# An expert stage that follows the stream at once, with its general path behind the last tile

## The chip, the cores and the metric

The kernel runs on one core of a Trainium2 chip. The metric is the time of one execution in microseconds on the device. Three runs of the kernel before took 480.69, 482.43 and 482.07 us, median 482.07.

## The reference

One layer of a graph network, followed by a mixture of eight experts of which two are chosen for each row. x is 4096 x 128, adj is 4096 x 4096 with mostly zeros. Cut to what matters:

```python
h = layernorm(x)
filt = tanh(adj * adj) * (adj > 0)
new_adj = filt with only the 350 largest values of each row kept
feat = relu(new_adj @ (tanh(h @ W_proj + b_proj) @ W_gcn) + b_gcn)
x = x + feat
xn = layernorm(x)
gate = xn @ Wg.T + bg;  top-2 experts per row, softmax over the two scores
out = x + sum over the two experts e:  p_e * (relu(xn @ W1[e].T + b1[e]) @ W2[e].T + b2[e])
```

The choice of the 350 largest only matters for rows with more than 350 positive entries. All others need no selection at all.

## The kernel before, in words

**The stream.** adj comes in 64 chunks of 512 target rows x 512 neighbours (1 MB each), eight chunks to a block of 512 rows, through four buffers (abuf). ScalarE squares each chunk and takes the tanh into tbuf, TensorE (PE) multiplies it with the projected features into PSUM (line 1320), and VectorE (DVE) counts the positive entries of each row: it adds 0/1 marks over the eight chunks of a block (mark_positive, lines 827 and 830, with two folds, 833 and 835). PE sums the marks over the partitions (block_counts, line 1331), DVE copies the counts out (counts_out).

**The routing.** Beside the stream each finished block is routed in steps spread over the chunks by the table START and the constants AT_...: features turned back and added to x, normalised, transposed, multiplied with the gate, the two best experts chosen (choose, choose_second), the rows' places within their expert found by PE (places, lines 1297 to 1304), the places turned into row numbers (assign). Then GpSimd (POOL) scatters the rows with their metadata to the DRAM tensor routed_rows (xs): eight indirect DMAs per block (scatter, line 592). The blocks go in the order of the list ORDER, counted from 0; "block 6" and "block 7" below are the last two of that count. Block 6 is routed at the stream's end and block 7 beside the expert tiles.

**The expert tiles.** The rows of an expert lie together, in tiles of 256 rows. There are always 39 tiles. The first 17 (N1) are full tiles that the first six blocks are sure to give; a table of their rows (first_r) and experts (first_e) is written by first_tiles on DVE before the stream ends. The tables of the rest (tile_ri, tile_ei) come from last_tiles, behind block 7. Part tiles are filled up by eight pad writes (pad_rows, line 436). For each tile SP issues a transposing DMA of the rows (xhl, in the memory of abuf's buffer 0, a ring of eight) and a small DMA of the metadata (xmeta). PE does layer 1 (lines 1427 to 1429), ScalarE the relu (relu_h), DVE the rounding rest (cut_h, line 1033), PE layer 2 (lines 1436 to 1449), ScalarE scales the result into ysb (y_out, a ring of eight), and POOL stores it with two indirect DMAs (store_tile, line 612) to the DRAM tensor expert_rows (ys). Behind store 5 POOL issues the scatter of block 7 (LAST_SCATTER). PE works on layer 1 of the next tile ahead of layer 2 of the present one. Tiles and stores are counted from 0.

**The general path.** Up to four rows of the first block with more than 350 positive entries are mended in the stream. If there are more, or others, all is mended and routed again. flag_rows and decide_redo compute redo_i from the counts of all blocks, and every engine reads it (read_redo) and jumps over the body of the general path where it is 0, as it is for these inputs. In the kernel before this stands between the stream and the tiles: the last block's counts are taken at the head of the last chunk, and PE totals the flags in the middle of it (line 1319).

**What a tile load waits for before.** SP's own queue order is: 64 chunk loads, the read of the decision, then all chunks squared and marked, the scatters of the first six blocks, the first table. From the ninth tile on it also waits for the store of the tile eight back, because xhl, xmeta and ysb go round together. Each tile's row number is read into a register by itself (line 440).

**The ending.** When all stores have landed, SP reloads expert_rows (line 473), DVE adds the two contributions of each row, ScalarE issues the output.

Of the kernel before, what the change touches and what calls it, by code (L numbers as in the profile page):

```python
# [14 lines left out]
def gnn_moe_layer(nc, x, adj_tiles, adj_rows, w_proj, b_proj, w_gcn, b_gcn,  # L15
# [33 lines left out]
    PADS = 12  # L49
# [18 lines left out]
    FFN = NCH + 1  # L68
    END = START[-1] + AT_ASSIGN + 1
# [7 lines left out]
    with ctx:  # L77
# [31 lines left out]
        xmeta = a_flat[:, 2048:2048 + NX * 4].rearrange("p (n s w) -> p n s w", n=NX, s=2)  # L109
# [5 lines left out]

        ident = sb("ident", [P, P])
# [118 lines left out]
        ps_flag = bank[7][:, 16:18]  # L235
# [3 lines left out]
        ps_y = bank[4][:, 0:2 * D]  # L239

# [66 lines left out]
        class RouteSems:  # L307

            def __init__(self, v):
                self.r1 = sem("s_r1" + v)  # L310
                self.x2 = sem("s_x2" + v)
                self.st = sem("s_st" + v)
# [85 lines left out]
        def _(sp):  # L398
# [18 lines left out]

            redo = read_redo(sp)
            with sp.If(redo > 0):
                sp.wait_ge(routed.xn, NB - 1)  # L420
# [7 lines left out]
                sp.wait_ge(rerouted.scat[0], NB // 2 * Q * 16)  # L428
                sp.wait_ge(rerouted.scat[1], (NB // 2 - 1) * Q * 16)
                sp.wait_ge(s_first, 2)  # L430

            def pad_rows():
                sp.wait_ge(s_padr, 1)
                for e in range(E):
                    row = sp.value_load(pad_i[0:1, e:e + 1], min_val=0, max_val=E * RS - TS)
                    sp.dma_start(xs[bass.ds(row, TS), :].rearrange("(p s) w -> p s w", p=P), pad[:, :, :]
                                 ).then_inc(s_pads, 16)

            def load_tile(t, u, table_r=tile_ri):
                row = sp.value_load(table_r[0:1, bass.ds(t, 1)], min_val=0, max_val=E * RS)  # L440
                sp.dma_start(xhl[:, u, :, :], xs[bass.ds(row, TS), 0:D].bitcast(fp16), transpose=True  # L441
                             ).then_inc(s_xl[u], 16)
                sp.dma_start(xmeta[:, u, :, :], xs[bass.ds(row, TS), D:ROW].rearrange("(s p) w -> p s w", p=P)
                             ).then_inc(s_xl[u], 16)

            sp.wait_ge(s_sq, NCH)
            sp.wait_ge(s_raw, NCH)
            for i in range(2):
                sp.wait_ge(routed.scat[i], SIX // 2 * Q * 16)
            sp.wait_ge(s_first, 1)  # L450
            sp.sem_inc(s_spare, 1)
# [1051 lines left out]
```

## Time and profile before

| | |
|---|---|
| median of three runs | 482.07 us (480.69 to 482.43) |
| profiled execution, its own time | 480.28 us |
| its span, first to last instruction | 478.5 us |
| PE, DVE, ACT, POOL busy | 84%, 77%, 71%, 43% of the span |
| PE, last placement matmuls to first expert matmul | 325.33 to 331.32 us |
| expert tiles, first layer-1 matmul to end of last store | 331.32 to 457.91 us |
| granted TensorE clock, mean of the span | 0.953 |

The profile is one execution. Busy shares are averages over stages with different limits, so they don't say what bounds any one stage; for that the timelines of the engines are read beside each other, where a row shows the start, the duration, the line and, in brackets, how long the engine was idle before it and what it waited for. SPq is SP's queue of DMA issues; its durations are those of the issue, not of the transfer.

### The profile page before, as it was taken

The page shows a single profiled execution, that of the slowest core. Times are in us where ns is not written, and L with a number is a line of the kernel's source. Part 1 is how long each engine was busy: PE and PEld are TensorE (multiplying, and loading weights), DVE is VectorE, ACT ScalarE, POOL GpSimd, SP SyncE. Part 2 cuts the span into 40 slices and gives each one's busy share as a digit, 9 for nine tenths or more (in the row PEclk, how much of TensorE's full clock was granted, in tenths as well). Part 3 has the DMA queues.
Part 4 walks back from the last instruction along what each step waited for, and adds up shares of the span by engine and source line. Part 5 has one row for each costly group of instructions (what it writes and reads, how often), then busy time and mean ns, then how long its engine had stood idle before and what let it go on. Part 6 is the DMA issues. An engine that isn't in the chain of part 4 may idle for free.

```text
span 478.5 us, 8180 instructions
## 1 busy us (share of the span) xinstructions
PE 401.3 (84%) x2456; PEld 244.4 (51%) x2456; DVE 366.4 (77%) x959; ACT 339.3 (71%) x345; POOL 205.6 (43%) x266
## 2 busy tenths in 40 slices
PE   0899989999798598999998799684898889999800
PEld 0455534444343244554454244333798779998800
DVE  5999987989999999967999999992787334444326
ACT  1789998799979589489997969831456556666500
POOL 2049860000007204502802658505467777776720
PEclk9999999999899889999999989888999999999965
DMA  7839986787467566765774859604545545444159
GB/s 233 308 129 361 373 289 231 257 285 279 125 231 242 198 216 230 264 255 180 298 278 173 298 188 320 211 3 66 88 85 151 108 100 95 81 96 89 36 192 334
DMA packets 57071, 95.41 MB, mean 199 GB/s; under 512 B 36740, under 2 KB 44088, under 8 KB 48832
## 3 DMA queue, kind: packets, MB, share of 16 engines
q1 hardware_dynamic: 45840, 79.80, 50.8%
q0 software_dynamic: 6048, 12.72, 8.9%
q10 hardware_dynamic: 5136, 2.30, 1.7%
q8 instruction: 25, 0.41, 0.3%
q14 instruction: 22, 0.18, 0.1%
HBM read 77.90 MB, written 12.67 MB: 189 GB/s over the span
## 4 chain that ended last, share of the span: by engine, by line
DVE 46%; PE 19%; issue 13%; DMA 7%; POOL 6%; ACT 4%; SPq 3%; ACTq 1%; DVEq 0%; POOLq 0%
DVE marks L830 17%; PE bank L1320 4%; POOL expert_rows L612 3%; ACT tbuf L1064 3%; DVE rowbf L679 2%; DMA tbuf<-expert_rows 2%; PE bank L1427 2%; PE bank L1448 2%; PE bank L1447 2%; PE bank L1449 2%; PE bank L1429 2%; PE bank L1428 2%; DMA abuf<-routed_rows 2%; PE bank L1264 1%; SPq L441 1%
## 5 line engine op out<-in xcount | busy, mean ns | idle before, releaser
L1320 PE MATMUL bank<-tbuf,g_sb 128*128 128x512 f32 x512 | 239.5, 616 | 1.4 <-ACT g_sb L1084 0.7
L592 POOL DMA_INDIRECT routed_rows<-aug,slots x64 | 88.0, 1375 | 156.0 <-DVE base L808 138.3
L1320 PEld LDWEIGHTS bank<-tbuf,g_sb 128*128 128x128 f32 x512 | 96.7, 197 | 112.0 <-issue 104.8
L830 DVE SCALAR_TENSOR_TENSOR marks<-abuf,marks 128x2048 bf16<-128x2048 int32 x56 | 129.5, 2312 | 1.2
L1064 ACT ACTIVATE tbuf<-abuf 128x2048 f32<-128x2048 f32 x64 | 121.5, 1898 | 6.5 <-PE bank L1320 2.6
L1068 ACT ACTIVATE tbuf<-tbuf 128x2048 f32<-128x2048 f32 x64 | 122.3, 1911 | 2.0
L1033 DVE SCALAR_TENSOR_TENSOR tbuf<-bank,tbuf 128x512 f16<-128x512 f32 x78 | 50.3, 686 | 58.2 <-ACT tbuf L1183 57.3
L612 POOL DMA_INDIRECT expert_rows<-abuf x78 | 76.7, 983 | 34.1 <-issue 22.1
L1183 ACT ACTIVATE tbuf<-bank 128x512 f16<-128x512 f32 x78 | 46.1, 596 | 19.7 <-PE bank L1429 16.2
L1447 PE MATMUL bank<-w2h,tbuf 128*128 x312 | 54.5, 219 | 2.7 <-DVE tbuf L1033 2.7
L1449 PE MATMUL bank<-w2h,tbuf 128*128 x312 | 54.3, 219 | 0.0
L1448 PE MATMUL bank<-w2l,tbuf 128*128 x312 | 54.3, 219 | 0.0
L1427 PE MATMUL bank<-abuf,w1h 128*128 128x256 f16 x156 | 43.1, 276 | 11.3 <-DMA abuf<-routed_rows 9.4
L1189 ACT ACTIVATE abuf<-bank,abuf 128x128 f32<-128x128 f32 x78 | 24.4, 363 | 36.7 <-PE bank L1449 35.0
L1429 PE MATMUL bank<-abuf,w1l 128*128 128x256 f16 x156 | 43.1, 276 | 0.0
L1428 PE MATMUL bank<-abuf,w1h 128*128 128x256 f16 x156 | 43.1, 276 | 0.0
L1447 PEld LDWEIGHTS bank<-w2h,tbuf 128*128 128x128 f16 x312 | 30.5, 98 | 3.7 <-issue 3.2
L1448 PEld LDWEIGHTS bank<-w2l,tbuf 128*128 128x128 f16 x312 | 30.5, 98 | 0.6
L1449 PEld LDWEIGHTS bank<-w2h,tbuf 128*128 128x128 f16 x312 | 30.5, 98 | 0.0
L501 POOL DMA_DIRECT2D wstage<-in_w x16 | 9.5, 593 | 42.8 <-DVE aug L636 24.9
L1210 PE MATMUL bank<-ident,nrm 128*128 128x128 f32 x40 | 7.8, 328 | 18.3 <-DVE nrm L636 10.0
L1427 PEld LDWEIGHTS bank<-abuf,w1h 128*128 x156 | 15.5, 99 | 14.1 <-issue 12.5
(216 smaller groups left out, 435.3 us busy)
## 6 DMA issues: line engine op xcount, KB each, us to landing
abuf<-in_adj_tiles SPq DMA_DIRECT2D x64, 1024.0 KB, 5.3
wstage<-in_w POOLq DMA_DIRECT2D x16, 256.0 KB, 5.4
tbuf<-expert_rows SPq DMA_DIRECT2D x8, 512.0 KB, 6.7
out<-xres ACTq DMA_DIRECT2D x8, 256.0 KB, 6.3
expert_rows<-abuf POOLq DMA_INDIRECT x78, 2.8
routed_rows<-pad SPq DMA_DIRECT2D x9, 130.0 KB
routed_rows<-aug,slots POOLq DMA_INDIRECT x64
abuf<-routed_rows SPq DMA_TRANSPOSE x39
```

The source lines that it names most:

```text
L592: pool.indirect_dma_start(xs, bass.IndirectOffsetOnAxis(ap=slots[:, i % 2, k * SUB + cc:k * SUB + cc + 1], axis=0), aug[:, i % 2, k, cc, : ...
L612: pool.indirect_dma_start(ys, bass.IndirectOffsetOnAxis(ap=xmeta[:, u, s, 0:1].bitcast(i32), axis=0), ysb[:, u, s, :], None, bounds_check= ...
L830: dve.scalar_tensor_tensor(mark, bits_in, 1.0, mark, ALU.min, ALU.add).then_inc(s_raw, 1)
L1064: act.activation(tbuf[:, n % NBUF, :, :], abuf[:, n % NBUF, :, :], ACT.Square).then_inc(s_sq, 1)
L1068: act.activation(tbuf[:, n % NBUF, :, :], tbuf[:, n % NBUF, :, :], ACT.Tanh).then_inc(s_t, 1)
L1320: last = pe.matmul(ps_feat[ib % 2][:, :], g_sb[:, c, :], tbuf[:, buf, cc, :], start=(c == 0), stop=(c == C - 1))
L1427: pe.matmul(dst, hi, xhl[:, u, 0, :], start=True, stop=False)
L1428: pe.matmul(dst, hi, xhl[:, u, 1, :], start=False, stop=False)
L1429: last = pe.matmul(dst, lo, xhl[:, u, 0, :], start=False, stop=True)
L1447: pe.matmul(dst, hs, hi, start=False, stop=False, skip_group_check=True)
L1448: pe.matmul(dst, hs, lo, start=False, stop=False, skip_group_check=True)
L1449: last = pe.matmul(dst, ls, hi, start=False, stop=(hb == HB - 1), skip_group_check=True)
```

## The change

It has four parts.

1. SP's tile loads no longer stand behind the decision, and the first eight wait for the chunks up to number 60 (NCH - NBUF + 1 = 61 squared and marked), no longer for all 64. The row numbers are read into registers up to eight at a time.
2. The last block's counts, the flags and the decision move into the tiles (COUNT = 2): PE counts ahead of layer 1 of tile 3, into bank 6, and totals the flags ahead of layer 1 of tile 4; DVE copies and flags behind cut_h of tile 2 and decides behind cut_h of tile 3. The marks of each chunk keep their own step.
3. The general path stands behind the last tile on every engine, and has its own run of all blocks and all tiles.
4. Rings: xmeta has a place for each of the 39 tiles; a tile's load waits for layer 1 of the tile eight back (s_h), and y_out waits for the store of the tile eight back (s_sc). The pad writes stand behind tile 14's load, not tile 12's.

The core of the diff; the general path's body, repeated for its own tiles, is left out:

```diff
-    PADS = 12
+    PADS = 14
...
+    COUNT = 2
...
-        xmeta = a_flat[:, 2048:2048 + NX * 4].rearrange("p (n s w) -> p n s w", n=NX, s=2)
+        xmeta = sb("xmeta", [P, NT, 2, 2])
...
+        def counts_of(ib):
+            return bank[6][:, 192:192 + SUB] if ib == NB - 1 else ps_cnt[ib % 2][:, 0:SUB]
...
+            def next_tiles(table_r, first, t0, t1):
+                rows = tile_rows(table_r, t0 - first, t1 - t0)
+                for t in range(t0, t1):
+                    row = rows[t - t0]
+                    if t >= NX:
+                        sp.wait_ge(s_h, (t - NX + 1) * 2)
+                    sp.dma_start(xhl[:, t % NX, :, :], xs[bass.ds(row, TS), 0:D].bitcast(fp16), transpose=True
+                                 ).then_inc(s_xl[t % NX], 16)
+                    sp.dma_start(xmeta[:, t % NT, :, :], xs[bass.ds(row, TS), D:ROW].rearrange("(s p) w -> p s w", p=P)
+                                 ).then_inc(s_xl[t % NX], 16)
...
+            sp.wait_ge(s_sq, NCH - NBUF + 1)
+            sp.wait_ge(s_raw, NCH - NBUF + 1)
+            for i in range(2):
+                sp.wait_ge(routed.scat[i], SIX // 2 * Q * 16)
+            sp.wait_ge(s_first, 1)
+            sp.sem_inc(s_spare, 1)
+            next_tiles(first_r, 0, 0, NX)
+            next_tiles(first_r, 0, NX, PADS + 1)
+            pad_rows(0)
+            next_tiles(first_r, 0, PADS + 1, N1)
+            last_loads(0, routed)
+
             redo = read_redo(sp)
             with sp.If(redo > 0):
...
-            sp.wait_ge(s_sq, NCH)
-            sp.wait_ge(s_raw, NCH)
...
-            for t in range(N1):
-                if t >= NX:
-                    sp.wait_ge(s_sc[t % NX], t // NX * 32)
-                load_tile(t, t % NX, first_r)
-                if t == PADS:
-                    pad_rows()
...
-                for m in range(NCH):
-                    if n == (m if m < NCH - 2 else m - 1):
-                        mark_positive(m)
-                if n == NCH - 1:
-                    counts_out(NB - 1)
-                    flag_rows()
+                if n < NCH:
+                    mark_positive(n)
...
+            for t in range(NT):
+                cut_h(t, t % 2)
+                ready_steps(FFN + t)
+                route_steps(FFN + t)
+                if t == COUNT:
+                    counts_out(NB - 1)
+                    flag_rows()
+                if t == COUNT + 1:
                     decide_redo()
+                if FFN + t == END:
+                    last_tiles()
...
+            def y_out(t, u):
+                if t >= NX:
+                    act.wait_ge(s_sc[u], t // NX * 32)
+                act.wait_ge(s_y, t + 1)
...
-                    if n == NCH - 1 and cc == CK // 2:
-                        pe.wait_ge(s_flagged, 1)
-                        pe.matmul(ps_flag, ones_bf[:, :], flagged[:, :], start=True, stop=True).then_inc(s_nflags, 1)
...
-                if n == NCH - 1:
-                    block_counts(NB - 1)
...
+            def beside_tile(t):
                 route_steps(FFN + t)
+                if t == COUNT:
+                    block_counts(NB - 1)
+                if t == COUNT + 1:
+                    total_flagged()
...
+            pe.wait_ge(s_cnt, NB - 1)
+            expert_tiles(0, beside_tile)
+
+            redo = read_redo(pe)
+            with pe.If(redo > 0):
```

How the instructions move, at three places. First SP, around the first tile's loads; the rows of before begin where the general path's body ends. Before:

```order
L426 REGISTER_ALU
L426 COMPARE_AND_BRANCH
L419 UNCONDITIONAL_BRANCH [waits s_first,s_scat1_again,s_scat0_again]
L440 TENSOR_LOAD first_r [waits s_scat1,s_first,s_scat0,s_sq,s_raw]
L440 ISA x2
L441 ISA
L441 DMA_TRANSPOSE abuf<-routed_rows 128x2x256
L443 ISA
L443 DMA abuf<-routed_rows 128x2x2
```

Now, from the last chunk loads on:

```order
L414 DMA abuf<-in_adj_tiles 128x2048 [waits s_raw,s_sq] x60
L418 DMA routed_rows<-pad 128x2x130 [waits s_padb]
L423 TENSOR_LOAD first_r [waits s_scat1,s_first,s_scat0,s_sq,s_raw]
L433 ISA
L433 DMA_TRANSPOSE abuf<-routed_rows 128x2x256
L435 ISA
L435 DMA xmeta<-routed_rows 128x2x2
```

The read of the decision and the body no longer stand ahead of the tiles; the waits are on the same semaphores, with lower values for s_sq and s_raw, and one register load serves eight tiles.

Second DVE at the stream's end; scores, m, hit, pick and oh belong to the choice of experts for block 6. Before:

```order
L830 SCALAR_TENSOR_TENSOR marks<-abuf,marks 128x2048 [waits s_raw,s_a2]
L830 SCALAR_TENSOR_TENSOR marks<-abuf,marks 128x2048 [waits s_raw,s_a3]
L833 TENSOR_TENSOR marks<-marks 128x1024 [waits s_raw]
L835 TENSOR_TENSOR marks<-marks 128x512 [waits s_ind]
L773 TENSOR_TENSOR scores<-bank,gate_b 128x32 [waits s_r3]
L726 TENSOR_REDUCE m<-scores 128x4 [waits s_r4,s_score]
L727 TENSOR_TENSOR hit<-scores,m 128x32 [waits s_dve]
L728 TENSOR_TENSOR hit<-hit,eidx 128x32 [waits s_dve]
L729 TENSOR_REDUCE pick<-hit 128x4 [waits s_dve]
```

Now, from the middle of that choice on:

```order
L754 TENSOR_REDUCE m<-masked 128x4 [waits s_dve]
L755 TENSOR_TENSOR hit<-masked,m 128x32 [waits s_dve]
L756 TENSOR_TENSOR hit<-hit,eidx 128x32 [waits s_dve]
L757 TENSOR_REDUCE pick<-hit 128x4 [waits s_dve]
L758 TENSOR_TENSOR oh<-eidx,pick 128x32 [waits s_dve]
L811 TENSOR_TENSOR ex<-m 128x4
L856 SCALAR_TENSOR_TENSOR marks<-abuf,marks 128x2048 [waits s_raw,s_a3]
L859 TENSOR_TENSOR marks<-marks 128x1024 [waits s_raw]
L861 TENSOR_TENSOR marks<-marks 128x512 [waits s_ind]
L817 COPY aug<-dest 128x4 x2
L819 TENSOR_SCALAR p<-ex 128x4 [waits s_ex]
```

The marks of chunk 63 (buffer a3) and their folds stood ahead of the choice of experts and now stand behind it.

Third PE, between layer 2 of tile 2 and layer 1 of tile 4; ident,nrm are the transposes of block 7's normalised rows. Before:

```order
L1448 MATMUL bank<-w2l,tbuf 128x128
L1449 MATMUL bank<-w2h,tbuf 128x128
L1210 MATMUL bank<-ident,nrm 128x128 [waits s_xt,s_xn]
L1210 MATMUL bank<-ident,nrm 128x128 x3
L1427 ISA [waits s_hs,s_xl4]
L1427 MATMUL bank<-abuf,w1h 128x256
L1428 MATMUL bank<-abuf,w1h 128x256
```

Now:

```order
L1459 MATMUL bank<-w2l,tbuf 128x128
L1460 MATMUL bank<-w2h,tbuf 128x128
L1243 MATMUL bank<-ident,nrm 128x128 [waits s_xt,s_xn]
L1243 MATMUL bank<-ident,nrm 128x128 x3
L1369 MATMUL bank<-flagged,ones_bf 128x2 [waits s_flagged]
L1438 ISA [waits s_hs,s_xl4]
L1438 MATMUL bank<-abuf,w1h 128x256
L1439 MATMUL bank<-abuf,w1h 128x256
```

The flags' total, which stood in the last chunk, is now in front of layer 1 of tile 4, with its wait for DVE's flags.

## Rows read from the trace of the kernel before

**Rows 1.** the page, its first line

```profile
span 478.5 us, 8180 instructions
```

**Rows 2.** timeline of PE, stream's end (start, us, ..., [idle before <-releaser])

```profile
309.52 5.78 PE L1320 MATMUL bank<-tbuf,g_sb 128*128 128x512 f32 x8
...
315.95 3.68 PE L1320 MATMUL bank<-tbuf,g_sb 128*128 128x512 f32 x8
...
323.50 0.18 PE L1319 MATMUL bank<-flagged,ones_bf 128*128 128x2 bf16 x1 [1.29 <-DVE flagged L865]
...
323.53 1.96 PE L1320 MATMUL bank<-tbuf,g_sb 128*128 128x512 f32 x4
...
325.33 0.19 PE L1297 MATMUL bank<-oh,before 128*128 128x64 bf16 x1
...
331.32 0.39 PE L1427 MATMUL bank<-abuf,w1h 128*128 128x256 f16 x1 [5.44 <-DMA abuf<-routed_rows]
...
335.95 0.28 PE L1427 MATMUL bank<-abuf,w1h 128*128 128x256 f16 x1 [1.24 <-DMA abuf<-routed_rows]
...
337.27 0.27 PE L1436 MATMUL bank<-b_hl,ones_h 128*128 x1
```

**Rows 3.** timeline of SP's queue, tile loads and pads

```profile
326.29 1.69 SPq L441 DMA_TRANSPOSE abuf<-routed_rows  x1
...
362.65 8.29 SPq L436 DMA_DIRECT2D routed_rows<-pad  x8
...
384.41 1.21 SPq L441 DMA_TRANSPOSE abuf<-routed_rows  x1
```

**Rows 4.** timeline of DVE, the stream's end

```profile
308.47 2.29 DVE L830 SCALAR_TENSOR_TENSOR marks<-abuf,marks 128x2048 bf16<-128x2048 int32 x1
...
311.74 7.08 DVE L830 SCALAR_TENSOR_TENSOR marks<-abuf,marks 128x2048 bf16<-128x2048 int32 x3
...
319.92 0.18 DVE L773 TENSOR_TENSOR scores<-bank,gate_b 128x32 f32<-128x32 f32 x1
...
322.56 0.15 DVE L815 COPY count<-bank 128x4 f32<-128x4 f32 x1
...
325.92 0.22 DVE L802 TENSOR_TENSOR place<-bank,base 128x64 f32<-128x64 f32 x1 [0.80 <-PE bank L1304]
```

**Rows 5.** timeline of PE, in the tiles

```profile
345.77 0.66 PE L1210 MATMUL bank<-ident,nrm 128*128 128x128 f32 x4
...
376.40 0.28 PE L1427 MATMUL bank<-abuf,w1h 128*128 128x256 f16 x1 [2.05 <-DMA abuf<-routed_rows]
...
389.73 0.28 PE L1427 MATMUL bank<-abuf,w1h 128*128 128x256 f16 x1 [1.31 <-issue]
...
404.85 0.27 PE L1436 MATMUL bank<-b_hl,ones_h 128*128 x1
...
407.61 0.27 PE L1436 MATMUL bank<-b_hl,ones_h 128*128 x1
```

**Rows 6.** the page's groups (xcount | busy, mean ns | idle before)

```profile
L592 POOL DMA_INDIRECT routed_rows<-aug,slots x64 | 88.0, 1375 | 156.0 <-DVE base L808 138.3
...
L612 POOL DMA_INDIRECT expert_rows<-abuf x78 | 76.7, 983 | 34.1 <-issue 22.1
```

**Rows 7.** timeline of POOL, scatters (L592) and stores (L612)

```profile
327.00 0.97 POOL L592 DMA_INDIRECT routed_rows<-aug,slots  x1 [19.53 <-DVE base L808]
...
358.36 0.98 POOL L612 DMA_INDIRECT expert_rows<-abuf  x1 [0.30 <-issue]
...
369.94 1.00 POOL L612 DMA_INDIRECT expert_rows<-abuf  x1 [0.30 <-issue]
...
456.93 0.98 POOL L612 DMA_INDIRECT expert_rows<-abuf  x1 [0.30 <-issue]
```

**Rows 8.** timeline of DVE, in the tiles

```profile
343.38 1.28 DVE L1033 SCALAR_TENSOR_TENSOR tbuf<-bank,tbuf 128x512 f16<-128x512 f32 x2
...
346.28 0.69 DVE L768 TENSOR_TENSOR aug<-nrm,aug 128x508 f16<-128x508 f32 x1
```

More of the change, by code:

```diff
@@ new lines, in pad_rows, with last_loads @@
+            def pad_rows(run):
+                sp.wait_ge(s_padr, run + 1)
+                sp.sem_inc(s_spare, 1)
+                for e in range(E):
+                    row = sp.value_load(pad_i[0:1, e:e + 1], min_val=0, max_val=E * RS - TS)
+                    sp.dma_start(xs[bass.ds(row, TS), :].rearrange("(p s) w -> p s w", p=P), pad[:, :, :]
+                                 ).then_inc(s_pads, 16)
+            def last_loads(run, rs):
+                sp.wait_ge(s_pads, 16 * ((run + 1) * E + 1))
+                for i in range(2):
+                    sp.wait_ge(rs.scat[i], NB // 2 * Q * 16)
+                sp.wait_ge(s_tab, run + 1)
+                sp.sem_inc(s_spare, 1)
+                for t in range(N1, NT, NX):
+                    next_tiles(tile_ri, run * NT, run * NT + t, run * NT + min(t + NX, NT))
@@ L427, in _ @@
                     fetch_rows(sp, general, r)
-                sp.wait_ge(rerouted.scat[0], NB // 2 * Q * 16)
-                sp.wait_ge(rerouted.scat[1], (NB // 2 - 1) * Q * 16)
+                for i in range(2):
+                    sp.wait_ge(rerouted.scat[i], NB // 2 * Q * 16)
+                pad_rows(1)
+                sp.wait_ge(s_pads, 16 * (2 * E + 1))
                 sp.wait_ge(s_first, 2)
[L432 to L437, printed above, removed]
@@ L602, in _ @@
                     scatter(i - 1, routed)
-            redo = read_redo(pool)
-            with pool.If(redo > 0):
-                for i in range(NB - 1):
-                    scatter(i, rerouted)
             def store_tile(t, u):
@@ L619, in _ @@
                     scatter(NB - 1, routed)
+            redo = read_redo(pool)
+            with pool.If(redo > 0):
+                for u in range(NX):
+                    pool.wait_ge(s_sc[u], ((NT - 1 - u) // NX + 1) * 32)
+                for i in range(NB):
+                    scatter(i, rerouted)
+                for t in range(NT, 2 * NT):
+                    store_tile(t, t % NX)
         @block.vector
@@ L954, in _ @@
                     split_bias()
[L955 removed]
+                if NK <= n < NCH and n % NK == OUT + 1:
                     counts_out(n // NK - 1)
@@ L1198, in _ @@
             y_out(NT - 1, (NT - 1) % NX)
+            redo = read_redo(act)
+            with act.If(redo > 0):
+                rounds = read_rounds(act)
+                with act.Fori(0, rounds) as r:
+                    tanh_rows(general, r)
+                    features_out(general, r)
+                    relu_rows(general, r)
+                for i in range(NB):
+                    copy_norm(i, rerouted)
+                    exp_diff(i, rerouted)
+                for t in range(NT, 2 * NT):
+                    relu_h(t, t % 2)
+                    if t > NT:
+                        y_out(t - 1, (t - 1) % NX)
+                y_out(2 * NT - 1, (2 * NT - 1) % NX)
             for g in range(NK):
```

190 lines of the change are left out of this document (87 added, 103 removed).

## The prediction

> **What bounds the kernel now.** I read the page first, then the chain of waits, then the timelines of PE, DVE, SP and POOL from 305 us on. The 478.5 us of the span [rows 1] fall into a stream over 64 chunks (to about 325 us), a gap, 39 expert tiles (to 457.9 us) and an ending. The stream up to chunk 60 is not touched by the change. The reader should look at four things.
>
> First the gap. PE's last placement matmul of the stream starts at 325.33, and it sits idle 5.44 us until the first expert tile at 331.32; the releaser is the load of that tile [rows 2]. SP issued it at 326.29 [rows 3], because it waits for the whole stream and then for the decision on the general path, which stands behind the counting of the last block. The second tile waits 1.24 us for its load too, so layer 2 of tile 0 starts only at 337.27 [rows 2].
>
> Second, DVE at the stream's end: three chunks of marks in a row until 318.82, then the routing of block 6 from 319.92, then counts and flags from 322.56 [rows 4]. PE stands 1.29 us inside the last chunk for those flags [rows 2].
>
> Third, the tiles. PE alone does one in 2.76 us (404.85 to 407.61) [rows 5]. POOL stores a tile with two indirect DMAs of 983 ns [rows 6], 0.30 us apart: 2.57 us. So once POOL lags, it can catch up only 0.19 us a tile. It lags after the last block's scatter: store of tile 5 ends at 359.34, eight scatters follow, and stores resume at 369.94 [rows 7]. From there 66 instructions of 1.283 us are 84.7 us, while 88.0 us pass until 457.91: 3.3 us of idle, made by waits of PE: 2.05 us for the load of a tile behind the eight pad writes (362.65, 8.29 us on SP's queue), and others [rows 3, 5, 7].
>
> Fourth, the ending: 478.5 - 457.91 = 20.6 us from POOL's last store to the end (reload, adds, output) [rows 1, 7], which the change leaves as it is.
>
> **The change, part by part.**
>
> *SP follows the stream.* The first eight tile loads now need only the squares and marks of chunk 60 (buffer 0, which they overwrite), the scatters of the first six blocks and the first table. The mark of chunk 60 ends at 310.76 [rows 4]. So tile 0 is issued near 311.5 instead of 326.29, about 15 us earlier. A load took 5.0 us from issue to use (326.29 to 331.32) [rows 2, 3], so it is there by 317. Eight rows come in one register load, so at under 2 us a tile the eighth lands by 332. Loads stop being a bound at the start. What is late next is PE's own chain.
>
> *DVE and PE at the stream's end.* DVE now chooses the experts of block 6 ahead of the last chunk's marks: chunk 62's marks end near 316.4 (311.74 plus two thirds of 7.08), the choosing takes 319.92 to 322.56, 2.6 us, so the one-hots stand at 319.0 and the marks end at 322.5. PE starts chunk 63 right behind chunk 62, at 315.95 + 3.68 = 319.63, with no counts or flags in it; its second half took 323.53 to 325.33 = 1.8 us, the whole thus 3.6, to 323.25. The placement takes 0.6 us (325.33 to 325.92) [rows 2, 4]: 323.85. DVE's assignment, POOL's scatter of block 6 (327.00 before) then start 2.1 us earlier, at 324.9 [rows 4, 7].
>
> *First tile.* Loading eight expert numbers into PE's registers costs between 0 (hidden by PE's queue) and 1.31 us (the "issue" wait at 389.73, where PE does the same) [rows 5]. I take the upper end, since the queue runs dry there: first layer 1 at 325.15. Then layer 1 1.32 us (335.95 to 337.27), transposes 0.66 us (345.77), layer 1 again 1.32 [rows 2, 5]: layer 2 of tile 0 at 328.45, 8.8 us earlier than 337.27. Bounds: 7.0 (a later and slow start) to 10.1 (registers hidden).
>
> The clock at this point: the chunk at 309.52 took 5.78 us, the one at 315.95 took 3.68, and tile 0 of before, behind 5.44 us of idle, had 0.39 us matmuls against 0.28 us at 335.95; but the half chunk behind the 1.29 us wait took 1.96, the pace of the 2.4 GHz level, where 0.39 us belongs to 1.2 GHz [rows 2]. The wait that I forecast is 1.3 us, so I count tile 0 as fast. The Trainium skill ("TensorE: Matmul & The Clock Gate", section "What's actually happening") says that the throttled clock is the default and that activity releases it. By that rule any gap ahead of the tiles puts the first tile's start in doubt; were its layer 1 slow, the sum would shrink by 1.3 us, and by the rows above by nothing.
>
> *Counts and flags inside the tiles.* The last block's counting matmuls stand ahead of layer 1 of tile 3 and cost 0.2 us. The flags' matmul stands behind the transposes of block 7, ahead of layer 1 of tile 4, and waits for DVE, which has normalise, the cut of the rows and now counts and flags between cut_h of tile 2 and of tile 3. From the end of cut_h (343.38 + 1.28) to the end of the cut (346.28 + 0.69) are 2.3 us [rows 8]; counts and flags add 0.94 (322.56 to 323.50) [rows 2, 4]: the flags are there 3.25 us behind that cut_h. PE's transposes ended 1.77 us behind it (345.77 + 0.66) [rows 5]. So PE waits 1.5 us more at layer 1 of tile 4. Queued behind are layer 1 and 2 and all that follows. The price lies between 0.9 (only cut_h pushed back) and 3.25 (nothing hides it); I take 1.6.
>
> *POOL.* Scatter of block 6 runs from 324.9 to 335.1, which delays the first two stores, but not the sixth: its own pace would put the end of store 5 at 335.1 + 6 x 2.57 = 350.5, PE's at 359.34 - 8.8 + 1.6 = 352.1 [rows 7]. The scatter of block 7 and the gaps take 10.6 us (359.34 to 369.94): stores resume at 362.7. PE's waits of before are mostly gone (next paragraph), so POOL works without idle: 362.7 + 84.7 - 0.3 = 447.1.
>
> *Rings and pads.* Pads stand two tiles later in the queue, and a tile's buffer is free when layer 1 has read it, not when its store has landed. The pads start by 355.5 at the latest (362.65 - 8.8 + 1.6) and last 8.3 us; tile 15 is then issued near 364.5 and lands at 369.5, against a need near 371 (328.45 + 14 x 2.76 + some 4 us of waits). Tile 17 waits for all scatters (about 364) and goes out near 368, not at 384.41 [rows 3]; need near 377. So the 2.05 us at 376.40 goes, and the cover that is left is 1.5 us or more. The store of eight tiles back is now waited for by ScalarE; POOL lags by 3 to 4 tiles, so this is hidden. If POOL lagged by eight, PE would run at POOL's pace, not slower.
>
> *PE's side.* It ends 8.8 - 1.6 + 2.05 = 9.25 us earlier, with some 0.7 us of its last stretch hidden behind POOL before, so it would let POOL end near 448.0.
>
> *The general path behind the last tile.* Every engine reads the decision and jumps over its body after its own last tile; SP, DVE and ACT are through with theirs before POOL's last stores. I cost it at nothing. The cover is POOL's lag; without it the price is 0 to 2.8 us (from the flags' matmul at 323.50 to SP's first load at 326.29 lay the decision, two register loads and a jump) [rows 2, 3].
>
> **Sum.** POOL ends between 447.1 (its own pace) and 448.0 (PE's); I take 447.6, 10.3 us earlier: -8.8 start, +1.6 flags, -3.1 idle of POOL. The profiled execution took 480.28 us (span 478.5 and 1.8 around it), so 470.0 on its scale. The median of the three runs, 482.07, stands 1.8 above it; on that scale 471.8.
>
> **Rivals.**
>
> A. *PE's chain loses more.* Slow first tile, registers and flags at their upper ends, the expert loads at tiles 16 and 32 in the open: PE, not POOL, sets the end. For it: POOL's margin over PE is under 1 us. Against it: no row shows more than the ends above. Gain 6 to 8 us: 474 to 476, 475 in the middle.
>
> B. *The head start is not taken.* PE still starts near 331.3 because something else releases it (features of the last block, the placement, the register loads). Then only the wait for the second tile, the slow first one and POOL's idle go: layer 2 of tile 0 at 331.32 + 3.3 = 334.6, -2.7 + 1.6 - 3.1 = -4.2: 477.9. Against it: every other wait of PE is over by 323.9.
>
> C. *Slower: POOL's scatters and stores cost what scatters cost in the mean.* A scatter takes 1375 ns in the mean of all 64, the stream's among them, against 983 ns of a store [rows 6]. Between 324.9 and the end POOL has 94 instructions (16 scatters, 78 stores). At 1.283 us they are 120.6 us; from 1.41 us on each (133 us) nothing is gained, and at 1375 + 300 ns they are 157 us, to 482: 24 us slower, 506. For it: 16 scatters and the first stores now lie closer to DVE's work. Against it: scatters and stores beside the tiles took 0.97 to 1.00 us [rows 7], with DVE's cut_h running.
> The Trainium skill ("SBUF — State Buffer", section "SBUF: two separate sides") tells why the stream's are longer: while DVE holds the port pair that both share, GpSimd cannot write descriptors. By that rule the price depends on which DVE operations run beside, and the tile stage's rows speak for the low one.
>
> **How the numbers follow.** Forecast (gain 8.5 to 12.2, where 12.2 is POOL without any idle from 324.9 on): 0.60. A: 0.23. B, or other losses of 5 us and more: 0.12, two thirds of it still faster. C and its like: 0.04. More than 12.2: 0.01. What a measurement can tell from no change is 0.5%, 2.4 us. Faster: 0.60 + 0.23 + 0.08 + 0.01 = 0.92; within: 0.04; slower: 0.04. The range takes in POOL's floor with the scatter of the runs (467.5) and B in part (477.5).
>
> **What would show it.** Right: SP's first tile load near 311; PE's first layer 1 near 325 with 0.27 us matmuls and no wait for a load after it; a wait for the flags of 1 to 2 us ahead of tile 4; POOL without idle from the scatter of block 7 to its end near 447. Wrong: a wait of PE for a load anywhere in the tiles, ScalarE waiting for a store, POOL's instructions over 1.0 us, or more than 20.6 us behind the last store.

## The result

The changed kernel takes 470.06 us (median of 10 runs, 469.29 to 472.47); the kernel before took 483.0 beside it (median of 10, 480.69 to 484.73). The ratio is 0.9738 [0.9715, 0.9761], some 12.7 us by the ratio. The forecast was 471.8, 10.3 less than the 482.07 of the three runs it started from. The time is inside the forecast, but it is a sum in which several terms missed and offset each other.

The profiled execution took 471.8 us (span 470.0); a second one (experiment 1) 469.1 (span 467.3). The kernel before has 480.28 (span 478.5) and, in its second profile, 485.29 (span 482.9). Up to chunk 60 the stream is untouched code, but it runs up to 3 us earlier or later from one execution to the next. To compare stages I count from one fixed event, the four transposes of block 6 ahead of the last three chunks, here in the two profiles of the kernel before (line 1210) and then of the changed one (line 1243):

```profile
308.62 1.12 PE L1210 MATMUL bank<-ident,nrm 128*128 128x128 f32 x4 [3.91 <-DVE nrm L754]
```

```profile
310.44 1.11 PE L1210 MATMUL bank<-ident,nrm 128*128 128x128 f32 x4 [3.91 <-DVE nrm L754]
```

```profile
309.98 1.11 PE L1243 MATMUL bank<-ident,nrm 128*128 128x128 f32 x4 [3.92 <-DVE nrm L780]
```

```profile
308.25 1.11 PE L1243 MATMUL bank<-ident,nrm 128*128 128x128 f32 x4 [3.92 <-DVE nrm L780]
```

PE of the changed kernel, first profile (start, duration, engine, line, operation, and in brackets the idle time before it with its releaser):

```profile
317.41 7.11 PE L1350 MATMUL bank<-tbuf,g_sb 128*128 128x512 f32 x16
...
324.36 0.19 PE L1330 MATMUL bank<-oh,before 128*128 128x64 bf16 x1
...
324.77 0.27 PE L1438 MATMUL bank<-abuf,w1h 128*128 128x256 f16 x1
...
327.82 0.27 PE L1447 MATMUL bank<-b_hl,ones_h 128*128 x1
...
338.39 0.18 PE L1369 MATMUL bank<-flagged,ones_bf 128*128 128x2 bf16 x1 [1.40 <-DVE flagged L891]
```

These answer to [rows 2]. The last two chunks run back to back; the first layer 1 (L1438) follows the placement with no bracket, so no idle, at 0.27 us a matmul. Layer 2 of tile 0 (L1447) starts 17.84 us behind the transposes, against 337.27 - 308.62 = 28.65 before: 10.8 us earlier. In the second profile of the kernel before it starts 27.36 us behind them, so the gain is 9.5 us against that one. The granted clock is 1.00 of full speed (the 2.4 GHz level) in tile 0 (324.77 to 327.80), where no idle precedes it, and was 0.50 (1.2 GHz) in tile 0 before (331.30 to 334.00), behind 5.44 us of idle. The 1.40 us for the flags is the only new wait of PE.

SP's queue, against [rows 3]: first tile load, pads, tile 17, reload of the outputs.

```profile
313.98 1.32 SPq L433 DMA_TRANSPOSE abuf<-routed_rows  x1
...
352.60 8.22 SPq L443 DMA_DIRECT2D routed_rows<-pad  x8
...
368.21 1.20 SPq L433 DMA_TRANSPOSE abuf<-routed_rows  x1
...
450.20 4.04 SPq L498 DMA_DIRECT2D tbuf<-expert_rows  x8
```

GpSimd, against [rows 7]: first scatter of block 6, first store, first scatter of block 7, first store behind it, last store.

```profile
326.03 0.96 POOL L617 DMA_INDIRECT routed_rows<-aug,slots  x1 [17.18 <-DVE base L834]
...
336.21 1.00 POOL L631 DMA_INDIRECT expert_rows<-abuf,xmeta  x1 [0.30 <-issue]
...
351.91 0.98 POOL L617 DMA_INDIRECT routed_rows<-aug,slots  x1 [0.30 <-issue]
...
362.21 1.00 POOL L631 DMA_INDIRECT expert_rows<-abuf,xmeta  x1 [0.30 <-ACT abuf L1206]
...
446.18 0.98 POOL L631 DMA_INDIRECT expert_rows<-abuf,xmeta  x1 [0.30 <-issue]
```

From 326.03 to 447.16 GpSimd has 94 instructions in 121.1 us, one per 1.29 us with its gap of 0.30 us. In the kernel before the same 94 took 130.9 us (327.00 to 457.91), of which some 10 us were idle beyond these gaps. So GpSimd is now the bound from its scatter of block 6 on, not only from block 7.

### The profile page after: what moved, and what is told of

It reads as the page before. It is cut to its first block, busy times and chain, and to the rows that moved or that the text cites. A ratio compares the mean times of both kernels' runs of the same rounds, so it can differ in the third digit from the quotient of the medians.

```text
span 470.0 us, 8103 instructions
## 1 busy us (share of the span) xinstructions
PE 399.9 (85%) x2456; PEld 244.1 (52%) x2456; DVE 366.8 (78%) x959; ACT 339.9 (72%) x345; POOL 205.8 (44%) x266
## 4 chain that ended last, share of the span: by engine, by line
DVE 47%; PE 28%; issue 10%; DMA 5%; ACT 4%; POOL 3%; ACTq 1%; SPq 1%; DVEq 0%; POOLq 0%
DVE marks L856 16%; PE bank L1350 8%; PE bank L1438 3%; ACT tbuf L1091 3%; PE bank L1440 3%; PE bank L1439 3%; PE bank L1458 3%; PE bank L1459 3%; PE bank L1460 3%; DMA tbuf<-expert_rows 2%; DVE rowbf L707 2%; POOL expert_rows L631 2%; PE bank L1297 2%; DVE nrm L780 1%; DMA wstage<-in_w 1%
## 5 line engine op out<-in xcount | busy, mean ns | idle before, releaser
L631 POOL DMA_INDIRECT expert_rows<-abuf,xmeta x78 | 76.8, 985 | 24.1 <-issue 21.7
L1206 ACT ACTIVATE abuf<-bank,xmeta 128x128 f32<-128x128 f32 x78 | 24.5, 365 | 38.7 <-PE bank L1460 36.5
L1438 PE MATMUL bank<-abuf,w1h 128*128 128x256 f16 x156 | 42.5, 273 | 1.9 <-issue 1.8
L1439 PE MATMUL bank<-abuf,w1h 128*128 128x256 f16 x156 | 42.5, 272 | 0.0
L1438 PEld LDWEIGHTS bank<-abuf,w1h 128*128 x156 | 15.3, 98 | 3.8 <-issue 2.4
```

Of the source, the lines that this page charges most:

```text
L631: pool.indirect_dma_start(ys, bass.IndirectOffsetOnAxis(ap=xmeta[:, t % NT, s, 0:1].bitcast(i32), axis=0), ysb[:, u, s, :], None, bounds_c ...
L1438: pe.matmul(dst, hi, xhl[:, u, 0, :], start=True, stop=False)
L1439: pe.matmul(dst, hi, xhl[:, u, 1, :], start=False, stop=False)
```

## The experiments

Ratios are to the kernel before, run beside each. Medians that lie under 1 us apart are not told apart by these runs.

**1. The changed kernel again** (after_again, no edit).

> The changed kernel once more, for a second profile of it. In its first profile GpSimd's last store is issued at 446.18 and ends at 447.16, but the first reload of the outputs on SyncE starts only at 450.20; the tail from 447.16 to the end of the span is 22.8 us, against 20.6 us from GpSimd's end in the kernel before. Theory: the longer tail is a matter of the one execution (the landing of the last store's DMA), and a second profile has 20.3 to 21.3 us of tail and a span nearer 467.5 to 468.5. Rival: something in the change makes the last store land later, and the tail is 22.5 to 23 us again. Either way the median is 470 us, within 0.5 us of the changed kernel's.

469.99 us, ratio 0.9708 [0.9672, 0.9745]. GpSimd's last store goes out at 444.18, the reload at 448.03; from GpSimd's end (445.16) to the end of the span are 22.1 us. The theory said 20.3 to 21.3, the rival 22.5 to 23. It is neither, but nearer to the rival, so most of the longer tail is not a matter of the one execution.

**2. Which of the loads' wait and the decision's place held the first tile?** Two runs, each with one half. late_loads is the changed kernel with the loads behind the whole stream:

```
-            sp.wait_ge(s_sq, NCH - NBUF + 1)
-            sp.wait_ge(s_raw, NCH - NBUF + 1)
+            sp.wait_ge(s_sq, NCH)
+            sp.wait_ge(s_raw, NCH)
```

> The changed kernel, except that SyncE again waits for the squares and marks of all 64 chunks instead of 61 before the first tile load. The mark of chunk 63 ends at 322.6 in the changed kernel's profile, against 312.13 for that of chunk 60, so the first load moves from 314.0 to some 324.5 and lands about 4 us later. Theory: the head start of the loads is worth its full effect up to the scatter of block 7, because GpSimd's stores are back to back behind it: layer 1 of tile 0 would start at some 329.5 instead of 324.8, the decision's place in the program stays as it is, the first stores wait for data, and the time is 474.5 to 476 us (+4.5 to +6). Rival: GpSimd's scatter of block 6 (it ends at 336.2) sets when stores start, the tiles come in time for it, and the time is 470 to 471 us (0 to +1).

474.89 us, ratio 0.9817 [0.9775, 0.9859]: +4.9, as the theory said, by a milder first step than it gave. The first load goes out at 321.83, and PE waits 2.92 us for it:

```profile
326.15 0.28 PE L1438 MATMUL bank<-abuf,w1h 128*128 128x256 f16 x1 [2.92 <-DMA xmeta<-routed_rows]
```

That is 3.1 us later than in experiment 1 (323.05), not 4.7. GpSimd then runs dry twice while PE fills up, which the rival excluded:

```profile
344.62 0.98 POOL L631 DMA_INDIRECT expert_rows<-abuf,xmeta  x1 [2.62 <-ACT abuf L1206]
...
348.24 0.98 POOL L631 DMA_INDIRECT expert_rows<-abuf,xmeta  x1 [1.35 <-ACT abuf L1206]
```

loads_only is the kernel before with the first eight loads sent early, and the decision still in the stream (xmeta has a tile of its own there, which the lines below leave out):

```
...
+            sp.wait_ge(s_sq, NCH - NBUF + 1)
+            sp.wait_ge(s_raw, NCH - NBUF + 1)
...
+            for t in range(NX):
+                load_tile(t, t, first_r)
+
             redo = read_redo(sp)
...
-            for t in range(N1):
+            for t in range(NX, N1):
```

> The kernel before, except that the first eight tile loads are issued when chunk 60 is marked (the values beside a tile's rows get a tile of their own in SBUF for this), ahead of SyncE's reading of the decision. The decision stays in the stream, loads from tile 8 on wait for stores as before, the pads stay behind tile 12. The general path is left as it stands and is not made ready for loads that went out before it; it is not taken with these inputs. Theory: GpSimd starts at 327.0 as before but loses the early idle of 3.48, 1.94, 1.14 and 1.35 us (6.7 us beyond the issue gaps of 0.30), keeps the later idle of 3.3 us: 6 to 7 us less than the kernel before, 476 to 477 us. Rival: without the new ring the stores that come earlier turn into a longer wait for loads behind the scatter of block 7, as in the run with the store wait: 480 to 482.5 us.

480.83 us, ratio 0.9905 [0.9869, 0.994]: the rival's time, but hardly for the rival's reason. SP does wait for stores now, 13.0 us in six waits against 0.6 us before, yet PE's waits for loads behind the scatter of block 7 sum to 3.45 us, between the 2.70 and the 4.84 of the two profiles of the kernel before. The gain is missing at the start already. The first load is out at 312.71, and yet PE starts 21.9 us behind the transposes (309.35 here), against 22.7 and 22.4 before:

```profile
312.71 1.32 SPq L420 DMA_TRANSPOSE abuf<-routed_rows  x1
```

```profile
331.28 0.28 PE L1437 MATMUL bank<-abuf,w1h 128*128 128x256 f16 x1 [4.66 <-issue]
```

The releaser is no longer a DMA; PE waits for nothing that has a semaphore. What its own queue did there are two rows of the view by line (line, operation, count, duration min/median/max in ns, first and last start):

```profile
L367 PEldq SEQ_ASSERT  x1: 28/28/28, 326.2 to 326.2; - x1
```

```profile
L359 PEldq TENSOR_LOAD <-first_e x3: 309/603/670, 330.4 to 382.8; - x3
```

The decision is in a register by 326.2; the next thing on PE's queue, the load of the expert numbers, starts at 330.4. In the program only the jump over the general path and three semaphore waits stand between the two, and in the changed kernel PE is past the same waits by 323.8. So the 4.2 us are put down to the jump. In the kernel before the two rows are

```profile
L367 PEldq SEQ_ASSERT  x1: 24/24/24, 325.4 to 325.4; - x1
...
L359 PEldq TENSOR_LOAD <-first_e x3: 310/600/615, 329.1 to 383.9; - x3
```

3.7 us apart, and 4.1 us in its second profile (327.3 to 331.4). In loads_only PE's first matmul comes 0.9 us behind the start of that register load. By that, as an estimate, PE would have been ready at 330.0 in the kernel before and at 332.3 in its second profile, 1.3 and 0.5 us ahead of the tile. The bracket [5.44 <-DMA] of [rows 2] named the one that ended last of two chains that ended 1.3 and 0.5 us apart. Counted from the transposes, layer 1 of tile 0 starts at 22.7 and 22.4 us in the kernel before, at 21.9 with the loads alone early, at 18.0 in late_loads, where the jump is gone and the loads are late (and the placement starts 2.1 us earlier by part 2 of the change), and at 14.8 in both profiles of the changed kernel. The Trainium skill ("Advanced Engine Details and Errata", "Control Flow Timing") puts a compare-and-branch at about 108 ns. This trace does not agree: the stretch that holds PE's jump is more than thirty times as long, and the measurement decides.

**3. The rings.** store_ring is the changed kernel with the old condition for a load, ring_pads12 the same with the old place of the pads too, and ring_only is the kernel before with the new condition.

```
-                        sp.wait_ge(s_h, (t - NX + 1) * 2)
+                        sp.wait_ge(s_sc[t % NX], t // NX * 32)
```

> The changed kernel, except that a tile's load into a ring place waits, as in the kernel before, for the store of the tile eight back instead of layer 1 of it on TensorE; the rings themselves stay apart. Stores rest between 351.6 and 362.2 (GpSimd scatters block 7 there), so in this kernel tile 14's load waits for a store behind the scatter, the pads (sent at 352.6 in the changed kernel) are issued behind it, and tiles 15 to 17 later still. Theory: TensorE waits for loads as in the kernel before and GpSimd runs dry at a second place: 476 to 480 us (+6 to +10), with a DMA wait on TensorE at layer 1 of tiles 15 to 18. Rival: GpSimd's instructions are so much the bound that TensorE makes the delay good: 470 to 471 us (0 to +1).

481.62 us, ratio 0.9968 [0.9937, 0.9999]: +11.6, more than the theory, nearly the whole gain. The pads go out at 367.93 instead of 352.60, since tile 14's load ahead of them waits for a store behind the scatter of block 7, and PE pays for it:

```profile
380.25 0.39 PE L1438 MATMUL bank<-abuf,w1h 128*128 128x256 f16 x1 [7.18 <-DMA xmeta<-routed_rows]
```

ring_pads12 has one more line:

```
-    PADS = 14
+    PADS = 12
```

> The changed kernel with its whole part 4 undone for the loads: they wait for the store eight tiles back, and the pads are issued behind tile 12 as in the kernel before, not behind tile 14. The run with the store wait and 14 pads took 481.62 us, nearly the time of the kernel before; TensorE waited 7.18 us for the load of tile 15, since the pads went out at 367.93. Theory: it was the pads' place that cost this, because behind tile 14 they stand behind a wait for a store that lies behind the scatter of block 7; with tile 12 they start near 352 to 354, tile 13 near 362, and TensorE waits 0 to 3 us: 471 to 474 us. Rival: the wait for stores costs it wherever the pads stand, since GpSimd is the bound and each load then follows a store: 478 to 482 us.

473.65 us, ratio 0.9789 [0.9738, 0.9841]: the theory's time, and a longer wait than its 0 to 3 us. The pads start at 353.80, yet the tile behind them is late:

```profile
367.86 0.39 PE L1438 MATMUL bank<-abuf,w1h 128*128 128x256 f16 x1 [4.38 <-DMA xmeta<-routed_rows]
```

So the new ring with its pads is worth 3.6 us beside the head start, and 8 of the 11.6 us were the combination of pads behind tile 14 with the old wait. The core of ring_only, in which xmeta has a place for each tile:

```
...
             def load_tile(t, u, table_r=tile_ri):
+                if t >= NX:
+                    sp.wait_ge(s_h, (t - NX + 1) * 2)
...
-                if t >= NX:
-                    sp.wait_ge(s_sc[t % NX], t // NX * 32)
                 load_tile(t, t % NX, first_r)
...
             def y_out(t, u):
+                if t >= NX:
+                    act.wait_ge(s_sc[u], t // NX * 32)
```

> The kernel before, except that a tile's load waits for layer 1 of the tile eight back instead of its store (with the values beside a tile's rows in a tile of their own, and ScalarE waiting for that store ahead of y_out). Loads still start behind the stream and the decision, the pads stay behind tile 12. Theory: only GpSimd's idle behind the scatter of block 7 goes, 3.3 us: 479.5 to 480.5 us. Rival: the ring is the larger part of the change, as the 11.6 us suggest that the store wait cost when it was put back: 474 to 476 us.

483.97 us, ratio 1.0003 [0.9978, 1.0027]. Both expectations fell: the ring alone is worth nothing. GpSimd has the same 10.3 us of idle. The traces show why: in the kernel before the old condition hardly held a load. SP's waits for stores ahead of its loads sum to 0.6 us in its first profile, and its second shows none. It sends one load every 2.6 to 2.7 us, each with its own register read, and the pads go out at 362.65 with the old condition and at 362.63 with the new one. In the changed kernel, which reads the rows eight at a time, loads that wait for nothing follow each other in 1.95 us; no run undoes that reading by eights alone.

**4. Counts and flags in the stream** (flags_in_stream): part 2 undone alone.

```
...
-                if n < NCH:
-                    mark_positive(n)
+                for m in range(NCH):
+                    if n == (m if m < NCH - 2 else m - 1):
+                        mark_positive(m)
+                if n == NCH - 1:
+                    counts_out(NB - 1)
+                    flag_rows()
...
```

The lines left out move PE's counting, its total of the flags and the decision back in the same way.

> The changed kernel, except that the last block's counts, the flags and the decision stand where they stood in the kernel before, in the last chunk's step of the stream (with VectorE's marks of the last two chunks a chunk early and the placement of blocks 6 and 7 behind them); the decision is still read only behind the last tile. It undoes part 2 of the change alone. Theory: GpSimd is the bound from the scatter of block 6 on, so what counts is that this scatter starts later again, by the 2.1 us that the forecast gave to the placement: 472 to 472.5 us (+2.0 to +2.5). Rival: TensorE's chain decides, and loses 2.0 us of work from the stream's end but saves the 1.40 us that layer 1 of tile 4 waits for the flags: 470.5 us (+0.6).

470.9 us, ratio 0.972 [0.9683, 0.9756]: +0.9, nearer to the rival's 470.5 than to the theory's 472 to 472.5; four runs from 470.44 to 472.43 don't settle it. The trace speaks for the theory as far as GpSimd goes. Its transposes stand at 310.13 and its scatter starts at

```profile
328.51 0.97 POOL L617 DMA_INDIRECT routed_rows<-aug,slots  x1 [19.52 <-DVE base L834]
```

which is 18.4 us behind them, against 16.05 in the changed kernel: 2.3 later. GpSimd's end, 139.3 behind the transposes, is 2.1 to 2.4 later than in the two profiles of the changed kernel. What came back is in the tail: 21.2 us from GpSimd's end, not 22.1 to 22.8.

**5. How near are GpSimd and PE to each other?** Two more edits and both together: COUNT = 10 instead of 2 (flags_late), and block 6 a step earlier (early_scatter):

```
                         choose_second(i, b, routed)
+                        if i == SIX:
+                            probabilities(i, b, routed)
+                            assign(i, routed)
...
-                    if n == START[i] + AT_PLACE:
+                    if n == START[i] + AT_PLACE - (i == SIX):
```

> The changed kernel, with the counts and flags in the step of tile 10 instead of tile 2, and with block 6 a step earlier: its probabilities and its assignment right behind its second choice on VectorE, ahead of the marks of chunk 63, and its placement matmuls one chunk earlier on TensorE. GpSimd works without idle from the scatter of block 6 on and ends 0.5 us behind TensorE's side, so either edit alone can give at most about that. Theory: the scatter starts some 3.3 us earlier (the marks of chunk 63 with their two sums are 3.4 us), TensorE's side gains the 1.4 us of the flags' wait, and the smaller of both counts: 1.9 us less, 468 us. Rival: with the scatter earlier GpSimd is through with it before the first tiles are ready, and the gain is under 0.5 us: 469.5 to 470 us.

468.35 us, ratio 0.9672 [0.9632, 0.9712], the theory's time. This is the lowest median of all kernels here, by 1.6 us against the changed kernel as repeated in experiment 1, but the intervals of the ratios overlap.

> The changed kernel, with the counts and flags in the step of tile 10 instead of tile 2, which is one half of the run called both (468.35 us). TensorE's wait for the flags, 1.40 us at layer 1 of tile 4, should go or shrink. Theory: GpSimd without idle is the bound from the scatter of block 6 on, so nothing comes of it: 469.6 to 470.2 us (0 to -0.4). Rival: TensorE sets the end of the tiles, and its 1.4 us are the gain of both: 468.4 to 468.8 us.

468.64 us, ratio 0.9681 [0.9645, 0.9718]: the rival's time.

> The changed kernel, with block 6 a step earlier alone (its probabilities and assignment ahead of the marks of chunk 63, its placement a chunk earlier), the other half of the run called both. There the scatter started 3.34 us earlier, but its first instruction took 2.89 us instead of 0.97, and GpSimd ended 1.2 us earlier. In the changed kernel TensorE's side is through 0.8 us ahead of the last tile's stores (443.44 + 0.63 against 444.88). Theory: GpSimd is the bound and this half gives what it can until TensorE's side is reached, 0.8 to 1.2 us: 468.8 to 469.3 us. Rival: without the flags' wait gone TensorE's side decides at once, and the gain is under 0.3 us: 469.7 to 470.2 us.

469.06 us, ratio 0.9692 [0.9655, 0.973]: the theory's time.

By their times the halves can't be told from each other or from both. The traces say a little more: GpSimd's end, counted from the transposes, is 137.2 and 136.9 us in the changed kernel, 136.8 with the flags late, 136.7 with the early scatter, 135.7 with both. In pool_no_path (experiment 6), where nothing ahead of the last store differs from the changed kernel, it is 136.6. So a half alone gives no more than the spread of one kernel, and both give 0.8 to 1.5 us. With the flags late, GpSimd has no idle from the scatter of block 6 on, just as with PE's 1.40 us in place. That is the theory's mechanism in spite of the rival's time, of which some may be the tail (21.6 us in this profile, 22.1 and 22.8 in those of the changed kernel). In the run with the early scatter alone the scatter starts 3.5 us earlier, its first instruction takes back 1.9, and GpSimd has a wait again, which the run with the flags late as well does not have:

```profile
323.15 2.89 POOL L617 DMA_INDIRECT routed_rows<-aug,slots  x1 [13.77 <-DVE base L834]
...
346.90 0.98 POOL L631 DMA_INDIRECT expert_rows<-abuf,xmeta  x1 [1.35 <-ACT abuf L1209]
```

The first of these rows is the other finding. Beside it DVE, in the same run, marks chunk 63:

```profile
322.91 2.29 DVE L856 SCALAR_TENSOR_TENSOR marks<-abuf,marks 128x2048 bf16<-128x2048 int32 x1
```

The scatter, 0.97 us elsewhere, ends 0.84 us behind the mark (326.04 against 325.20), and 0.12 us behind the fold that follows the mark at once (L859, 325.23 to 325.92). In the run with both edits the same two distances are 0.85 and 0.12 us. The Trainium skill ("SBUF — State Buffer", "SBUF: two separate sides") says that a VectorE operation with two SBUF inputs, as the mark and the fold have, holds the port pair that it shares with GpSimd for the whole instruction against a GpSimd operation that reads SBUF, and that the other blocks fully. This trace agrees.

**6. Why the last store lands later** (pool_no_path): the general path is left out on GpSimd, so that neither the decision's load nor the jump stands behind the last store there.

```
-            redo = read_redo(pool)
-            with pool.If(redo > 0):
...
```

> The changed kernel, with the general path left out on GpSimd alone: behind the last store GpSimd neither loads the decision nor jumps over the scatters and stores of a second run (which is not taken with these inputs). In the profiles so far the last store takes 2.12 to 2.13 us from its issue to its landing where GpSimd read the decision before its stores (the kernel before, loads_only, ring_only), and 2.61 to 3.90 us where it reads it behind them (3.73 and 3.56 in the changed kernel). Theory: the read and the jump behind the last store make it land 1.5 us later, and the landing here is 2.1 us, the time 468.3 to 468.8 us (-1.2 to -1.7). Rival: the landing depends on how full GpSimd's queue is, since GpSimd has no idle here, and stays at 3.5 to 3.8 us: 470 us (within 0.4).

469.01 us, ratio 0.9694 [0.9659, 0.973]. The last store takes 3.02 us to land: neither the 2.1 of the theory nor the rival's 3.5 to 3.8, and inside the 2.61 to 3.90 us of the kernels that keep GpSimd's path behind the tiles. So GpSimd's own read and jump are not shown to delay it. The chain that ended last, in the kernel before, the changed one and this one (start, duration, what):

```profile
456.93 2.13 DMA expert_rows<-abuf
```

```profile
446.18 3.73 DMA expert_rows<-abuf,xmeta
```

```profile
443.31 3.02 DMA expert_rows<-abuf,xmeta
```

A row of the DMA view goes with it. In the last 12 us around the last store, the changed kernel and this run fetch instructions on a second queue:

```profile
q14 instruction: 6, 0.05, 1.5%
```

```profile
q14 instruction: 4, 0.03, 0.9%
```

(packets, MB, share of 16 engines). The kernels that jump ahead of the tiles (the two profiles of before, loads_only, ring_only) have none there and land in 2.12 to 2.13 us; all with the jumps behind the tiles have 4 to 6 and 2.61 to 3.90 us. That is a correlation over 14 profiles; that the fetches of the engines that jump delay the store is argued, not shown.

**7. The kernel before again** (before_again, no edit).

> The kernel before once more, for a second profile of it. Its first profiled execution took 480.28 us, while its runs have a median of 483. Theory: the profiled execution was a quick one in the stream, so a second profile has its stretch up to the first expert tile later by up to 2.7 us (layer 1 of tile 0 at 331.3 to 334) and the same 147 us behind that. Rival: the stretch behind the first tile varies, with other waits of TensorE for loads in the tiles: 148 to 150 us there.

485.29 us, span 482.9. The stream is 1.8 us later (308.62 to 310.44), as the theory had it, and 150.1 us pass behind layer 1 of tile 0 (332.82), as the rival had it. The wait behind the pads, 2.05 us in [rows 5], is

```profile
379.72 0.39 PE L1427 MATMUL bank<-abuf,w1h 128*128 128x256 f16 x1 [4.84 <-DMA abuf<-routed_rows]
```

and GpSimd's idle is 12.7 us instead of 10.3 (what the 94 instructions take beyond 120.6 us).

## Why the forecast held, and where its steps missed

*The start of the tiles (-8.8).* The place was right, the size was 2.0 us short of the 10.8 against the profile that I worked from, and the reason given was half of the reason. Of the miss, 1.3 us are the register load of eight expert numbers, for which I took the upper end of 0 to 1.31; there is no idle ahead of the first layer 1, so it is hidden. The rest is a placement that ended 0.4 us earlier and four transposes between layer 1 of tile 0 and of tile 1 that took 0.43 us and not 0.66. Layer 1 took 1.31 us, as forecast, and the clock was granted in full. The reason: I gave the whole gain to the loads, costed the general path's move at nothing, and wrote against rival B that every other wait of PE was over by 323.9. It was not. loads_only shows PE inside the jump until 330.4, although the load went out at 312.71. Rival B's mechanism is what happens with the loads alone; part 3 of the change, the term I set to zero, lets the head start be taken. My bound for that jump, 0 to 2.8 us, was read on SP; on PE it took 3.7 and 4.1 us in the two profiles of the kernel before.

*The flags (+1.6).* 1.40 us at the place forecast. By the trace of flags_late it costs next to nothing, as GpSimd is the bound there.

*GpSimd (end at 447.6, -10.3).* Its end moved 12.1 to 12.4 us against the transposes. I had PE set the end of store 5 (352.1) and GpSimd idle-free only behind it. With PE 2.0 us earlier than forecast, GpSimd is idle-free from the scatter of block 6. Its own pace, which I gave as 350.5 for store 5, was the right line: 351.6 in a stream that ran 1.4 later. So the gain at GpSimd's end lies at the far end of my range. I gave that end as 12.2; my own terms make it 12.4 (457.91 - 324.9 - 120.6).

*Rings and pads.* No load is waited for in the tiles, as forecast. The 2.05 us was one execution's value; the other has 4.84. And the term is no sum: alone the ring gives 0, beside the head start 3.6, and without it the head start would lose nearly all if the pads stood behind tile 14.

*The tail (20.6, unchanged).* Missed: 22.1 and 22.8 us. By the forecast's own list this was a sign of a wrong step. Of the 1.5 to 2.2 us more, 1.4 and 1.6 are the landing of the last store, which I took as unchanged; the rest lies behind the start of the reload. What delays the landing stays open.

*The sum.* Counted from the transposes, the spans of the changed kernel are 9.9 and 10.8 us shorter than that of the profile I worked from: 12.1 to 12.4 gained at GpSimd's end, 1.5 to 2.2 given back in the tail. The forecast of 10.3 came out because these two misses offset, which was luck. That the medians differ by more lies in the kernel before: the profile I read stands at the low end of its runs, and against the second one the same count gives 12.4 to 13.4.

Rival A (PE sets the end) stood about 1 us from deciding, as experiment 5 shows. Rival C's dear scatter exists, once, in the runs that start it beside a mark; in the changed kernel the marks are over by then.

## What to carry to other kernels

A wait in the profile names the chain that ended last; before crediting its whole length to that chain, look up what else on the waiting engine's own queue (a register load, a jump over a body) ends at about the same time, since removing one of two can leave the start nearly where it was: here the loads alone gave 0.5 to 0.8 us, and the whole change 7.6 to 7.9. Where two engines run within a microsecond of each other, single edits can drown in the spread, and only the pair was seen in the traces. Read at least two profiles of the same kernel before taking a wait for a load as a fixed term.

## What the runs showed of the hardware

The jump over a body that is not run cost PE 3.7 to 4.2 us, in four profiles, between the decision's load and the next load on its queue, with no row in between; whether the length of the body makes the price is not shown. The loads of expert numbers cost PE nothing ahead of tile 0 (no idle at 324.77), and 1.32 us of idle ("issue") at 379.07, behind register loads that start at 377.0. In the tiles GpSimd's indirect DMAs keep one pace, some 0.98 us and 0.30 us between, however little they move: in the changed kernel's last 12 us around the last store its queue moved 0.00 MB in 201 packets, at the pace of the full tiles. An indirect store landed 2.1 to 3.9 us after its issue at the same place of the program.
